# Attention scores of two images from one matrix product, with the two images on the two halves of the partitions

### What is the reference?

```python
TOKENS = 36 + 2
q = (x @ Mq).reshape(B, 8, 38, 64)   # B = 64 images, 8 heads of 64
k = (x @ Mk).reshape(B, 8, 38, 64)
v = (x @ Mv).reshape(B, 8, 38, 32)
scores = jnp.einsum('bhqk,bhck->bhqc', q, k)
att = softmax(scores / sqrt(64), axis=queries)
out = jnp.einsum('bqhc,bhcd->bqhd', att.reshape(B, 38, 8, 38), v)
```

### Which lines change?

The buffers of queries and keys take all 128 partitions: the first image of a pair lies on partitions 0 to 63, the second on 64 to 127. The keys have two columns for each token; on each half of the partitions every second one is filled and the others are zero, so that one product of a head over 128 partitions and 76 columns of keys gives the scores of both images on 76 partitions, those of the images in turns. 16 score products a group take the place of 32. Each copy out of PSUM becomes two, one for each image, of 64x152 in place of 64x304. The columns of zeros are written once, by a longer memset of GpSimd, on which the first copies of keys now wait. The values go to every second partition, and softmax and products with the values work on 76 partitions in place of 128. The stages keep their keys in the order.

```diff
-SLACK64 = 32
+KEYED = 2 * TOKENS
...
-        ("q64", [KEY, 2, GROUP64], F32), ("k64", [KEY, 2, GROUP64 + SLACK64], F32),
+        ("q64", [P, 2, GROUP_PAIRS, IMAGE64], F32), ("k64", [P, 2, GROUP_PAIRS, IMAGE64, 2], F32),
...
-    def keys64(side, g, pair, half):
-        return side[:, g % 2, 0:GROUP64].rearrange("k (t g) -> k t g", g=HEADS)[:, :, 4 * pair + 2 * half:4 * pair + 2 * half + 2]
-
-    def projected(pair, rows):
-        return banks[rows, PROJ + pair, 0:2 * GROUP].rearrange("k (n t) -> k t n", n=2)
+    def side_of(b):
+        return slice(KEY * b, KEY * b + KEY)
+
+    def queries_of(b, g):
+        return q64[side_of(b), g % 2]
+
+    def keys_of(b, g):
+
+        return k64[side_of(b), g % 2, :, :, b]
+
+    def two_groups(of_image, pair, half):
+        return of_image.rearrange("k i (t g) -> k i t g", g=HEADS)[:, :, :, 4 * pair + 2 * half:4 * pair + 2 * half + 2]
+
+    def projected(b, pair, rows):
+        return banks[rows, PROJ + pair, 0:2 * GROUP].rearrange("k (n i c t) -> k c i t n", n=2, c=2, t=TOKENS)[:, b]
...
-        return banks[:, PROJ:PROJ + 2, 0:IMAGE64]
+        return banks[0:KEYED, PROJ:PROJ + 2, 0:IMAGE64]
...
-                sp.dma_start(vbd[64 * b:64 * b + TOKENS, g % 2, pair, :, b, :],
+                sp.dma_start(vbd[b:KEYED:2, g % 2, pair, :, b, :],
...
-            nc.gpsimd.memset(k64[:, :, GROUP64:], 0.0).then_inc(slack_zero, 1)
+            nc.gpsimd.memset(k64[:], 0.0).then_inc(slack_zero, 1)
...
                 act.wait_ge(proj_made, 4 * g + 2 * part + pair + 1)
+                if g == 0 and part:
+                    act.wait_ge(slack_zero, 1)
                 if g >= 2 and pair == 0:
                     act.wait_ge(score_made, g - 1)
-                nc.scalar.activation(keys64(side, g, pair, 0), projected(pair, slice(0, KEY)), ACT.Copy,
-                                     scale=1 / W_SCALE).then_inc(proj_even, 1)
+                for b in range(2):
+                    last = nc.scalar.activation(two_groups(side(b, g), pair, 0), projected(b, pair, slice(0, KEY)),
+                                                ACT.Copy, scale=1 / W_SCALE)
+                last.then_inc(proj_even, 1)
...
+                if g == 0 and part:
+                    dve.wait_ge(slack_zero, 1)
                 if g >= 2 and pair == 0:
                     dve.wait_ge(score_made, g - 1)
-                nc.vector.tensor_scalar(keys64(side, g, pair, 1), projected(pair, slice(KEY, P)), 1 / W_SCALE, None,
-                                        ALU.mult).then_inc(proj_odd, 1)
+                for b in range(2):
+                    last = nc.vector.tensor_scalar(two_groups(side(b, g), pair, 1), projected(b, pair, slice(KEY, P)),
+                                                   1 / W_SCALE, None, ALU.mult)
+                last.then_inc(proj_odd, 1)
...
-        def score(image):
-            pair, b = image // 2, image % 2
-
+        def score(pair, half):
             def stage(g):
-                if image == 0:
+                if (pair, half) == (0, 0):
                     pe.wait_ge(proj_even, 4 * g + 4)
                     pe.wait_ge(proj_odd, 4 * g + 4)
-                    if g == 0:
-                        pe.wait_ge(slack_zero, 1)
-                for h in range(HEADS):
-                    at = image * IMAGE64 + TOKENS * h
-                    last = nc.tensor.matmul(
-                        banks[KEY * b:KEY * b + KEY, PROJ + pair, TOKENS * h:TOKENS * h + TOKENS],
-                        k64[:, g % 2, at:at + KEY], q64[:, g % 2, at:at + TOKENS], start=True, stop=True)
-                if image == GROUP_IMAGES - 1:
+                for h in range(HEADS // 2 * half, HEADS // 2 * (half + 1)):
+                    last = nc.tensor.matmul(banks[0:KEYED, PROJ + pair, TOKENS * h:TOKENS * h + TOKENS],
+                                            k64[:, g % 2, pair, TOKENS * h:TOKENS * h + TOKENS].rearrange("k t b -> k (t b)"),
+                                            q64[:, g % 2, pair, TOKENS * h:TOKENS * h + TOKENS], start=True, stop=True)
+                if (pair, half) == (1, 1):
                     last.then_inc(score_made, 1)
...
-                        prob[:, g % 2, pair, h:IMAGE64:HEADS],
-                        vbd[:, g % 2, pair, h].rearrange("p b d -> p (b d)"), start=True, stop=True)
+                        prob[0:KEYED, g % 2, pair, h:IMAGE64:HEADS],
+                        vbd[0:KEYED, g % 2, pair, h].rearrange("p b d -> p (b d)"), start=True, stop=True)
```

More of the change, by code:

```diff
@@ L206, in program @@
         ("b1wide", [P, PIX_BLOCKS, P], F32), ("m32", [P, DIM_BLOCKS, DIM], F32), ("rows40", [PICKED, DIM], F32),
-        ("g1", [P, PIX_BLOCKS], F32), ("b1", [P, PIX_BLOCKS], F32)], tokens_end + 2 * (2 * GROUP64 + SLACK64) * 4)
+        ("g1", [P, PIX_BLOCKS], F32), ("b1", [P, PIX_BLOCKS], F32)], tokens_end + 2 * GROUP_PAIRS * 4 * IMAGE64 * 4)
     (ident, w_stage, xn, bounds, pow_consts, gather_at, add_at, slot_weight, slot_w, spare_of, lane_hot, fields), top = region(w_end, [
@@ L500, in shares @@
             pool.wait_ge(share_ready, g + 1)
-            nc.gpsimd.tensor_tensor(by_head(prob[:, g % 2]), by_head(prob[:, g % 2]),
-                                    share[:, g % 2].unsqueeze(2).to_broadcast([P, 2 * HEADS, TOKENS]), ALU.mult
+            nc.gpsimd.tensor_tensor(by_head(prob[0:KEYED, g % 2]), by_head(prob[0:KEYED, g % 2]),
+                                    share[0:KEYED, g % 2].unsqueeze(2).to_broadcast([KEYED, 2 * HEADS, TOKENS]), ALU.mult
                                     ).then_inc(prob_ready, 1)
@@ L650, in exps @@
             use(ACT.Exp)
-            nc.scalar.activation(prob[:, g % 2], prob[:, g % 2], ACT.Exp, scale=KEY ** -0.5).then_inc(exp_ready, 1)
+            nc.scalar.activation(prob[0:KEYED, g % 2], prob[0:KEYED, g % 2], ACT.Exp, scale=KEY ** -0.5).then_inc(exp_ready, 1)
         def outputs(pair):
@@ L766, in _ @@
                                     (1.331, high_xT), (1.790, values), (6.328, norm4), (6.511, high_x4)]),
-                 (GROUPS, group_key, [(-0.101, even_keys(q64, 0, 0)), (0.022, even_keys(q64, 0, 1)),
-                                      (0.152, even_keys(k64, 1, 0)), (0.272, even_keys(k64, 1, 1)), (0.871, exps),
+                 (GROUPS, group_key, [(-0.101, even_keys(queries_of, 0, 0)), (0.022, even_keys(queries_of, 0, 1)),
+                                      (0.152, even_keys(keys_of, 1, 0)), (0.272, even_keys(keys_of, 1, 1)), (0.871, exps),
                                       (1.304, outputs(0)), (1.698, outputs(1))]),
@@ L876, in centre @@
                 dve.wait_ge(o_made, 2 * (g - 1))
-            nc.vector.reduce_max(most[:, g % 2], by_bank_head(scores()), axis=X).then_inc(most_ready, 1)
+            nc.vector.reduce_max(most[0:KEYED, g % 2], by_bank_head(scores()), axis=X).then_inc(most_ready, 1)
             dve.wait_ge(most_ready, g + 1)
-            nc.vector.tensor_tensor(by_bank_head(prob[:, g % 2]), by_bank_head(scores()),
-                                    most[:, g % 2].rearrange("p (b h) -> p b h", b=2).unsqueeze(3)
-                                    .to_broadcast([P, 2, HEADS, TOKENS]), ALU.subtract).then_inc(centred, 1)
+            nc.vector.tensor_tensor(by_bank_head(prob[0:KEYED, g % 2]), by_bank_head(scores()),
+                                    most[0:KEYED, g % 2].rearrange("p (b h) -> p b h", b=2).unsqueeze(3)
+                                    .to_broadcast([KEYED, 2, HEADS, TOKENS]), ALU.subtract).then_inc(centred, 1)
         def totals(g):
             dve.wait_ge(exp_ready, g + 1)
-            nc.vector.reduce_sum(total[:, g % 2], by_head(prob[:, g % 2]), axis=X).then_inc(total_ready, 1)
+            nc.vector.reduce_sum(total[0:KEYED, g % 2], by_head(prob[0:KEYED, g % 2]), axis=X).then_inc(total_ready, 1)
             dve.wait_ge(total_ready, g + 1)
-            nc.vector.reciprocal(share[:, g % 2], total[:, g % 2]).then_inc(share_ready, 1)
+            nc.vector.reciprocal(share[0:KEYED, g % 2], total[0:KEYED, g % 2]).then_inc(share_ready, 1)
         def stats4(t):
@@ L1115, in _ @@
                                     (6.787, logits)]),
-                 (GROUPS, group_key, [(-0.160, odd_keys(q64, 0, 0)), (-0.001, odd_keys(q64, 0, 1)),
-                                      (0.093, odd_keys(k64, 1, 0)), (0.256, odd_keys(k64, 1, 1)), (0.724, centre),
+                 (GROUPS, group_key, [(-0.160, odd_keys(queries_of, 0, 0)), (-0.001, odd_keys(queries_of, 0, 1)),
+                                      (0.093, odd_keys(keys_of, 1, 0)), (0.256, odd_keys(keys_of, 1, 1)), (0.724, centre),
                                       (0.937, totals)]),
@@ L1373, in _ @@
                  (GROUPS, group_key, [(-0.208, project(0, 0)), (-0.135, project(0, 1)), (0.083, project(1, 0)), (0.247, project(1, 1)),
-                                      (0.438, score(0)), (0.670, score(1)), (0.699, score(2)), (0.716, score(3)),
```

(1 more changed line is left out.)

### What does the profiler show before the change?

One profiled execution on the slowest core, in us unless ns is written; L12 is line 12 of the kernel. 1 busy time (PEld: TensorE's weight loads), 2 busy tenths in 40 slices (PEclk: granted clock), 3 DMA queues, 4 the chain that ended last, 5 costly groups with the idle time before them and its releaser, 6 DMA issues.

```text
span 784.6 us, 20010 instructions
## 1 busy us (share of the span) xinstructions
PE 698.2 (89%) x7380; PEld 604.3 (77%) x7380; DVE 431.8 (55%) x955; ACT 360.5 (46%) x665; POOL 295.8 (38%) x377
## 2 busy tenths in 40 slices
PE   3588999999999999998786728999999999999992
PEld 3367888889988989897675616888888888888881
DVE  4577656766655655475588962444444444444441
ACT  3345445446655555574644322444444444444441
POOL 2343333334333432343411440534534534534522
PEclk9689979989999999997897858999999999999996
DMA  5354323333333222246663260323223223313322
GB/s 193 115 141 134 104 76 85 109 87 98 87 87 92 78 71 78 85 142 185 209 204 108 94 187 1 48 36 54 46 35 53 46 34 53 44 37 53 42 28 26
DMA packets 62405, 68.36 MB, mean 87 GB/s; under 512 B 26084, under 2 KB 54796, under 8 KB 62196
## 3 DMA queue, kind: packets, MB, share of 16 engines
q1 hardware_dynamic: 52740, 54.34, 23.2%
q0 software_dynamic: 9600, 13.11, 10.7%
HBM read 45.94 MB, written 21.76 MB: 86 GB/s over the span
## 4 chain that ended last, share of the span: by engine, by line
PE 79%; DVE 10%; ACT 3%; issue 3%; DMA 2%; POOL 2%; SPq 0%; DVEq 0%; ACTq 0%
PE banks L1406 23%; PE banks L1425 10%; PE banks L1279 8%; PE banks L1232 7%; PE banks L1214 6%; PE banks L1166 6%; PE banks L1248 5%; PE banks L1321 4%; PE banks L1432 2%; PE banks L1156 2%; DVE expert_w L956 1%; PE banks L1193 1%; PE banks L1367 1%; DVE prob L879 1%; DVE most L877 1%
## 5 line engine op out<-in xcount | busy, mean ns | idle before, releaser
L1406 PE MATMUL banks<-xh,expert_w 128*128 128x256 f16 x1650 | 194.8, 275 | 10.3 <-issue 10.3
L1406 PEld LDWEIGHTS banks<-xh,expert_w 128*128 x1650 | 160.6, 99 | 32.5 <-issue 10.7
L561 POOL DMA_INDIRECT out<-yo,add_at x50 | 79.8, 1595 | 171.2 <-ACT yo L761 163.6
L1279 PE MATMUL banks<-xTs,expert_w 128*128 128x128 f16 x1254 | 88.5, 233 | 15.3 <-DVE prod_a L915 12.7
L734 ACT ACTIVATE silu<-banks 128x512 f32<-128x512 f32 x75 | 44.8, 597 | 113.2 <-PE banks L1406 113.2
L1425 PE MATMUL banks<-expert_w,hT 128*128 x750 | 94.2, 273 | 2.3 <-DVE hT L1107 2.0
L1279 PEld LDWEIGHTS banks<-xTs,expert_w 128*128 128x128 f16 x1254 | 80.9, 105 | 18.7 <-issue 17.0
L1085 DVE SCALAR_TENSOR_TENSOR prod<-banks,silu 128x512 f32<-128x512 f32 x50 | 34.6, 692 | 91.4 <-ACT silu L734 91.4
L1425 PEld LDWEIGHTS banks<-expert_w,hT 128*128 128x128 f16 x750 | 73.2, 98 | 11.4 <-issue 2.9
L1214 PE MATMUL banks<-xnT,mqk 128*128 128x152 f16 x768 | 65.4, 241 | 6.5 <-DVE prob L879 4.2
L472 POOL TENSOR_TENSOR sd<-mv,pow_consts 128x1 f32<-128x1 f32 x76 | 22.3, 294 | 129.6 <-DVE mv L814 46.6
(11 more groups left out here) (183 smaller groups left out, 1076.6 us busy)
## 6 DMA issues: line engine op xcount, KB each, us to landing
w_stage<-in_pieces SPq DMA_DIRECT2D x24, 768.0 KB, 4.6
pix<-in_patches SPq DMA_DIRECT2D x19, 384.0 KB, 4.4
h_d<-h SPq DMA_DIRECT2D x19, 128.0 KB, 3.8
v_d<-v SPq DMA_DIRECT2D x19, 128.0 KB, 2.0
vbd<-v_d SPq DMA_DIRECT2D x64, 38.0 KB
attn_d<-ob SPq DMA_DIRECT2D x32, 76.0 KB
h1t<-h_d SPq DMA_DIRECT2D x19, 128.0 KB, 2.9
attn_t<-attn_d SPq DMA_DIRECT2D x19, 128.0 KB, 2.9
```

Source lines behind the costliest of these rows:

```text
L561: pool.indirect_dma_start(out[:], bass.IndirectOffsetOnAxis(ap=add_at[:, SLOT_HALVES * t.k + half:SLOT_HALVES * t.k + half + 1], axis=0), ...
L1279: last = nc.tensor.matmul(banks[:, bank, at:at + P], w[:, d, wp, cols:cols + P], xTs[:, t, xp, d], start=d == 0 and (wp, xp) == (0, 0), st ...
L1406: last = nc.tensor.matmul(banks[:, bank, ROUTED_TILE * block:ROUTED_TILE * block + ROUTED_TILE], pieces(d, wp, slice(cols + P * block, col ...
```

### How fast was the old version?

| what | before |
|---|---|
| median of three runs | 786.78 us |
| profiled execution, its own time | 786.46 us |
| its span in the trace | 784.6 us |
| PE busy | 698.2 us (89%) |
| DVE busy | 431.8 us (55%) |
| ACT busy | 360.5 us (46%) |
| POOL busy | 295.8 us (38%) |
| chain that ended last, share of PE | 79% |
| chain, score products (L1232) | 7% |
| score products, 1,024 records | 61.6 us, first at 51.3, last at 358.1 us |
| copies of queries and keys by ACT (L644), 64x304 each | 439 ns for keys, 433 ns for queries |

### Did it help?

The kernel now needs 2.8% less time.

The kernel after the change takes 761.28 us (median of four runs, 759.85 to 761.83) beside 786.47 us before (four runs in the same comparison, 780.91 to 787.5): a ratio of 0.9717, 95% interval 0.9671 to 0.9763. In a second comparison it took 762.37 us beside 779.97 us: 0.9763 (0.9715 to 0.9812). The kernel after hardly moves between the two; the kernel before does, and its own runs spread over 9 us.

The account below looks back on a forecast made before the run. The prediction took TensorE to bound the kernel during attention: 786.8 us less 25 us for score products, plus 6 us for new waits and the longer memset, gives 768 us, 8 times in 10 between 756 and 781 us.

Parts of the forecast that it names:

- TensorE bounds the attention stage: Attention, 240 to 300 us: TensorE busy 59.91 of 60 us, so shortening its list shortens the time if copies keep up.
- What the products save: Score products: half the records removed saves 1.3 to 1.5 us a group, 16 times, 21 to 24 us.
- a record of the new product: Wide score product, 76 columns over 128 partitions: 60 to 65 ns each, 32 a group, 2.0 us a group.
- The average of 52 ns: Old score products at full clock: 48 took 2.51 us, 52 ns each, so a group's 64 take 3.3 us.
- near the old one: Wide score product: between old record (52 ns) and f32 transpose (108 ns), near the old since the moving side is unchanged.
- 10 us more work on VectorE and ScalarE each: Split copies: perhaps 150 ns more, four times a group, on each engine; mostly hidden, as both have 40% idle.
- 5 us of new waits: Softmax chain and next projection find less work in front of them, as the order suited longer score blocks: 5 us lost.
- 1 us for the longer memset: Early in the kernel, the longer memset costs 1 us.
- a little more: Score products where the clock is low: saving rises from 21 to 24 us to 25 us.
- The strongest case against: Wide record costs 108 ns like transposes, PE saves nothing, doubled copies (10 us) reach the path: 795 us; slower given 0.05.

### Why was the prediction right, and which of its terms were off?

**What sets the time.** The prediction said that TensorE bounds the attention stage, so that taking products off its list shortens the kernel. Right, and this is the main cause of the result. With half of the narrow score products left out, those of every second image, and nothing else changed than that the results of the rest all go to the lower partitions, the kernel took 755.5 us beside 782.0 us, 26.5 us less (22 to 31 by the interval), where the blocks of score products in the timeline are 23 us shorter. With every wide product done twice it took 791.7 us, 30.4 us more than the kernel after, where the blocks are 34.5 us longer. Most of what is taken off TensorE in this stage comes out as time.

**What the products save.** Forecast: a record of the new product takes 60 to 65 ns against 52, which saves 21 to 24 us (its own figures give 20 to 23), with the low clock 25. The average of 52 ns came from the longer of two blocks of scores in a group, 48 records in 2.51 us. The shorter one was overlooked. Its 16 records take 1.05 us, 66 ns each (kernel before; the start of the next block behind it):

```profile
264.46 1.12 PE L1232 MATMUL banks<-q,k 64*64 64x38 f32 x16
265.51 2.14 PE L1166 MATMUL banks<-wtok,zT 128*128 128x256 f16 x18
```

So a group's scores took 3.56 us and not 3.3. After the change 8 records take 0.54 us and 24 take 1.61, 2.15 us in all; 67 ns a record, more than forecast. The two errors cancel: 1.4 us a group, 22.5 us in 16 groups.

**What the wider product costs: next to nothing in these blocks.** Half of the products, narrow ones, take 0.59 and 1.52 us a group, only 0.04 us less than the wide ones. Blocks of 8, 16 and 24 narrow records take 0.59, 1.05 and 1.52 us, so each record adds 58 ns, and 0.12 us comes on top for a block; a wide record adds 68 ns (24 in 1.60, 48 in 3.24 us). The block of 48 narrow records, with products of three images, is quicker than these steps say, 2.51 us for 2.9; why was not tried. It is in such long blocks that the width counts: with the full number of products and split copies the blocks differ by 12 us over the kernel, and the times by 11.6 us (780.1 us narrow, 791.7 us wide). With half of them the blocks differ by 0.7 us; with split copies narrow products took 763.1 us, wide ones 762.4 and 761.3 us. With unsplit copies wide products took 3.9 us more (755.5 and 759.4 us), but that kernel's own early memsets account for it: its first score product started at 55.0 us against 50.3, and from there to the last one the two took 276.7 and 276.2 us. The prediction held the new record to be near the old one because the moving side is unchanged; what grew with it is the weight load, 76 columns in place of 64, and the partitions, 128 in place of 64, which were not changed apart. The Trainium skill, "TensorE: Matmul & The Clock Gate", section "LDWEIGHTS (loading the stationary operand)", says that a load's time goes with its columns and not with its partitions; by its formula 12 more columns are an estimated 10 ns, and the step from 58 to 68 ns agrees with that. The durations of the load records do not show it: median 135 ns for 64 columns, 148 for 76, and 141 for the 128 columns of the transposes.

**What the rest costs.** Forecast: 10 us more work on VectorE and ScalarE each, mostly hidden, 5 us of new waits and 1 us for the longer memset. The busy times rose by 9.8 and 11.1 us. From the first to the last score product TensorE was idle for 9.6 us before and for 16.2 us after (16.1 us in a second trace), so the new waits are 6.6 us. The stretch in the kernel before and in the kernel after (us, busy time of TensorE with its records, granted clock, DMA share, GB/s):

```profile
51.30:358.10 306.80, 297.16 (x3778) 0.95 0.34 95
...
53.30:330.90 277.60, 261.37 (x3266) 1.00 0.37 104
```

Another 2.6 us were lost outside this stretch, 2.0 of them ahead of it (0.8 in the second trace after). The waits are not all of the split copies: 1.2 us in the trace were for the DMA that lays out the values. Put into the kernel before by themselves, the split copies cost nothing (780.1 us beside 782.0 us; TensorE idle for 9.4 us). With TensorE's list shortened their price is not pinned down. With wide products the kernel with unsplit copies took 3.0 us less (759.4 and 762.4 us), though its memsets made its first score product start at 55.0 us, against 52.1 to 53.3; with narrow products it took 7.6 us less (755.5 and 763.1 us), but there TensorE was not idle for longer (13.5 and 12.7 us), and the clock fell three times in place of once. In both pairs softmax and the layout of the values differ as well.

**What the prediction left out: the clock.** It took the low clock before only as "a little more" on the score products, and worked from one trace. That trace was of one of the longer executions of the kernel before: its granted clock had a mean of 0.92 over the span, while 20 other executions had 0.919 to 0.939 and took 778.5 to 787.3 us. From 44 to 334 us it fell to one half six times, which is 15.5 us of full speed lost (one minus the clock, summed); in the first trace after it fell not once. Everything else on TensorE got faster with it: the projections of queries and keys, the same 768 records, were busy for 65.4 us before and 60.1 us after, the embedding products 49.6 and 45.3 us.

**The sum, and its luck.** In the two profiled executions TensorE was busy for 297.2 us of the stretch before and 261.4 us after, 35.8 us less: 22.5 us are the score products, and the other 13 us are work that did not change and ran at a higher clock. With 6.6 us of new waits and 2.6 us outside the stretch this gives their 26.6 us. Without the clock it would be an estimated 13 us. The forecast was 25 - 6 = 19 us; measured were 25.2 us (786.47 to 761.28 us) and, in the second comparison, 17.6 us (779.97 to 762.37 us). So the path was right, the products were put 2.5 us too high and the costs 3 us too low, and a term that the sum did not have made up for most of both in the one comparison and for more in the other; that the time came near the forecast is in part luck.

**How far the clock is the change's own doing stays open.** By the mean loss over whole executions, 51 to 52 us of full speed before and 44 after, it is worth at most 7 or 8 us of the gain on average; the trace of the kernel before lost more than most. For the change: the two kernels that differ only in the width of the products, with split copies, had mean clocks over the span of 0.936 (narrow) and 0.942 (wide); with the full number of products it was 0.935 and 0.947. In eight traces there are seven falls with TensorE busy without a gap for the 3 us before, three in the kernel before, three in it with split copies, one in the kernel after with narrow products; all came within a block of narrow score products or at most 0.8 us behind one, though blocks and these 0.8 us together are an estimated quarter of the stage. In the four traces with wide products each fall had a wait of 0.9 us or more in the 3 us before it. Against it: with unsplit copies and half the products it was the narrow kernel that had the higher mean (0.9425 against 0.939) and no fall without a wait, and a second trace of the kernel after had two falls.

**The other side.** The strongest case against was a wide record as dear as a transpose, 108 ns, with the copies on the path, 795 us in all: the record took 67 ns, and all new waits and delays together some 9 us.

### What carries over to other kernels?

Where an engine is busy all the time in a stage, count what its instructions take from start to start in the timeline, not how long each lasts, and do it for every block of the kind: here 48 records took 52 ns each and 16 took 66, and only both together gave the 23 us that leaving half of them out takes off the blocks. Small products that fill a quarter of the array are worth joining even with zeros in between: one joined product for two took a group's scores from 3.56 to 2.15 us, as much as leaving out every second one (2.11 us). A copy split in two was free while TensorE had its full list (780.1 us beside 782.0 us); ask for its price at the shortened list, and change nothing else with it, or the price stays between 3 and 8 us as here. A sum of differences between kernels in a row always ends at the measured gain and tests nothing; a second account, such as busy and idle time of the bounding engine, does. And before one trace is taken as the baseline, look at the granted clock of several executions: the time of the kernel before spread over 9 us.

### What had not been expected of the hardware

The clock fell to one half with TensorE busy all the time: in the kernel before it went from 1.00 to 0.50 at about 106 us, within a run of narrow score products, and came back at about 116 us, with no wait in the timeline from 103 to 119 us. The Trainium skill, "TensorE: Matmul & The Clock Gate", section "What's actually happening", has the gate follow how busy the engine has been; the falls behind waits of 1.9 us agree with that, this one does not, and the measurement decides: TensorE had no gap before it, and the clock fell. Six more falls of this kind came in or just behind blocks of products of 64 partitions by 64 columns, none in the four traces with 128 by 76. What about the narrow products it is, if it is they and not the short transposes and value products among them, was not tried apart.
